# The experts' output taken out of PSUM by ScalarE and added to x by GpSimd, in the FFN iterations

### What does this kernel compute?

```python
x = x + tanh(g_xattn[0]) * wkv(layernorm(x), ctx)                  # a scan over time
x = x + tanh(g_ffn[0])   * ffn(layernorm(x))                       # Hadamard, silu gate, 1024 wide
x = x + tanh(g_xattn[1]) * attention(layernorm(x), ctx, mask)
x = x + tanh(g_ffn[1])   * experts(layernorm(x))                   # top 1 of 8, rank 64

def experts(x):
    prob = softmax(x @ Wg.T)                                       # (tokens, 8)
    gate = argmax(prob)
    h = einsum('nd,erd->ner', x, A) * one_hot(gate)[:, :, None]
    return einsum('ner,eor->no', h, Bw) * 4.0 * prob[gate]
```

### What does the change do?

In iterations with an FFN (2 to 7) two ScalarE activations copy `up_p0`, scaled by `mcoef`, to a new SBUF tile `y_s`, and GpSimd adds it to x in one operation of 128x512. The last two iterations keep `combine` on VectorE. The ScalarE copies stand behind the copy of `n4h` and before the norm; GpSimd's add stands at the end of its iteration. TensorE waits at the end of an iteration for the copies, VectorE waits for them before it writes `mcoef` again, and the store waits for GpSimd.

```diff
# SyncE
-                    sp.wait_ge(S["out_dve"], after("out_dve", "x4_1", g))
+                    if ffn:
+                        sp.wait_ge(S["out_pool"], after("out_pool", "x4", g))
+                    else:
+                        sp.wait_ge(S["out_dve"], after("out_dve", "x4_1", g - (GROUPS - 2)))
# GpSimd, end of an iteration
+                if last and ffn:
+                    pool.wait_ge(S["out_act"], after("out_act", "y_1", i - 2))
+                    pass_wait(pool, pool_passed, i)
+                    nc.gpsimd.tensor_tensor(xg(i - 2), xg(i - 2), y_s[:, :, :].rearrange("p b d -> p (b d)"), ALU.add)\
+                        .then_inc(S["out_pool"], 1)
# ScalarE, between the copy of n4h and the norm
+                if last and ffn:
+                    act.wait_ge(S["out_pe"], after("out_pe", "y", i - 2))
+                    act.wait_ge(S["moe_dve"], after("moe_dve", "coef", i - 2))
+                    pass_wait(act, act_passed, i)
+                    for b in range(GB):
+                        nc.scalar.activation(y_s[:, b, :], up_p[0][:, b * D:(b + 1) * D], ACT.Copy,
+                                             scale=mcoef[:, b:b + 1]).then_inc(S["out_act"], 1)
# VectorE
-                if last and (ffn or not att):
+                if last and not ffn and not att:
                     combine()
...
                     dve.wait_ge(s, after("moe_dve", "rinv", g))
+                    if last and ffn:
+                        dve.wait_ge(S["out_act"], after("out_act", "y_1", i - 2))
                     nc.vector.tensor_scalar(mcoef, mrinv, tg4, None, ALU.mult).then_inc(s, 1)
# TensorE, end of an iteration with an FFN
+                if last:
+                    pe.wait_ge(S["out_act"], after("out_act", "y_1", e))
```

More of the change, by code:

```diff
@@ L65 @@
     out_pe="y",
+    out_act="y_0 y_1",
+    out_pool="x4",
     out_dve="x4_0 x4_1",
@@ L190, in flamingo_kernel @@
         ranked = sb("ranked", [P, GB, EXPERTS])
+        y_s = sb("y_s", [P, GB, D])
         onehot = sb("onehot", [P, GB, EXPERTS], bf16)
```

### What does the profiler show before the change?

The page is one execution under the profiler, slowest core; times in us unless marked ns, Lnnn a source line. Parts: engine busy times, 40 slices in busy tenths (PEclk is TensorE's granted clock), DMA queues, the critical chain, the costliest instruction groups (busy, mean ns, idle before and its releaser), DMA issues.

```text
span 284.6 us, 6102 instructions
## 1 busy us (share of the span) xinstructions
PE 252.7 (89%) x2030; PEld 196.8 (69%) x2030; DVE 216.0 (76%) x541; ACT 156.1 (55%) x347; POOL 141.5 (50%) x139
## 2 busy tenths in 40 slices
PE   0699999669967999999999999999999999998864
PEld 0245766558846877787869787878797879886642
DVE  3788989767987897789788978897889876555441
ACT  3766586277626942594259525952595258425340
POOL 2479984655842593159315941494149414320402
PEclk9999999999999999999999999999999999999799
DMA  6999100000000000100000000000000010000000
GB/s 202 410 436 414 69 1 0 2 0 1 2 0 3 0 0 2 39 0 0 0 37 0 0 0 37 0 0 0 37 0 0 0 39 0 2 0 37 2 37 37
DMA packets 3344, 13.14 MB, mean 46 GB/s; under 512 B 633, under 2 KB 1017, under 8 KB 2562
## 3 DMA queue, kind: packets, MB, share of 16 engines
q1 hardware_dynamic: 3330, 12.96, 11.6%
HBM read 10.87 MB, written 2.10 MB: 46 GB/s over the span
## 4 chain that ended last, share of the span: by engine, by line
issue 27%; POOL 23%; PE 20%; DVE 16%; ACT 10%; POOLq 1%; DMA 1%; ACTq 0%; DVEq 0%
POOL h_h L411 6%; PE gate_p L1110 6%; POOL rstd L337 5%; PE down_p L1209 5%; DVE rden L774 3%; ACT n L500 3%; PE up_p L1110 3%; POOL y_t L364 2%; POOL ev L351 2%; POOL hm_h L440 2%; DVE st L728 2%; POOL num L357 2%; ACT tanh_g L593 2%; POOL bfly L273 1%; DVE z_g L916 1%
## 5 line engine op out<-in xcount | busy, mean ns | idle before, releaser
L500 ACT ACTIVATE n<-x_all,shift,rstd 128x256 f32 (+1 forms) x64 | 34.8, 593 | 58.2 <-DVE shift L751 47.5
L337 POOL TENSOR_TENSOR rstd<-var,neg_half 128x2 f32<-128x2 f32 x32 | 22.4, 701 | 71.4 <-DVE var L739 65.0
L1110 PE MATMUL gate_p<-n2h,gate_h 128*128 128x256 f16 x384 | 47.1, 273 | 1.8 <-DVE n2h L931 1.8
L1209 PE MATMUL down_p<-down_h,h_h 128*128 128x256 f16 x384 | 46.4, 273 | 2.0 <-DVE down_h L885 1.6
L1110 PE MATMUL up_p<-n2h,up_h 128*128 128x256 f16 x384 | 47.1, 273 | 0.0
L1209 PEld LDWEIGHTS down_p<-down_h,h_h 128*128 128x128 f16 x384 | 36.4, 98 | 10.6 <-ACT h_h L582 2.1
L411 POOL TENSOR_TENSOR h_h<-h_f,h_h 128x512 f16<-128x512 f32 x32 | 37.0, 1158 | 12.6 <-ACT h_h L582 12.6
L1110 PEld LDWEIGHTS gate_p<-n2h,gate_h 128*128 128x128 f16 x384 | 36.5, 98 | 7.7 <-issue 3.0
L1110 PEld LDWEIGHTS up_p<-n2h,up_h 128*128 128x128 f16 x384 | 36.8, 98 | 6.7 <-issue 1.8
L440 POOL TENSOR_TENSOR hm_h<-raw_gate,hm_h 128x512 f16<-128x512 f32 x16 | 18.5, 1160 | 24.7 <-ACT hm_h L606 24.7
L593 ACT ACTIVATE tanh_g<-gate_p,small 128x256 f32<-128x256 f32 x64 | 26.8, 473 | 7.2 <-PE gate_p L1110 7.0
(11 more groups left out here) (202 smaller groups left out, 414.4 us busy)
## 6 DMA issues: line engine op xcount, KB each, us to landing
c_all<-ctx_tok SPq DMA_DIRECT2D x1, 2048.0 KB, 22.9
out_tok<-x_all SPq DMA_DIRECT2D x8, 256.0 KB, 2.0
x_all<-x_tok SPq DMA_DIRECT2D x1, 1792.0 KB, 15.6
v_all<-ctx_chan SPq DMA_DIRECT2D x1, 1792.0 KB, 19.6
raw_gate<-w_gate_t SPq DMA_DIRECT2D x1, 1024.0 KB, 7.7
raw_up<-w_up_t SPq DMA_DIRECT2D x1, 1024.0 KB, 9.7
raw_down<-w_down_t SPq DMA_DIRECT2D x1, 1024.0 KB, 11.8
a_w<-a_t SPq DMA_DIRECT2D x1, 512.0 KB
```

Of the source, the lines that this page charges most:

```text
L337: nc.gpsimd.tensor_tensor(rstd[k][:, :], var[k][:, :], neg_half[:, :], ALU.pow)\
L500: nc.scalar.activation(dst[:, b, :], src(b), ACT.Identity, bias=shift[k][:, b:b + 1], scale=rstd[k][:, b:b + 1])\
L1110: o = nc.tensor.matmul(dst, lhs(a), rhs(b), start=first and n == 0, stop=last and n == 2)
L1209: o = nc.tensor.matmul(down_p[:, b * D:(b + 1) * D], h_h[a][:, m, b * T:(b + 1) * T], down_h[w][:, m, :], start=a == w == m == 0, stop=(a, ...
```

### How fast was the old version?

| | us |
|---|---|
| median of 3 runs (287.02 to 288.8) | 287.46 |
| the profiled execution | 286.4 |
| its span | 284.6 |
| TensorE matmuls busy | 252.7 (89%) |
| VectorE busy | 216.0 (76%) |
| ScalarE busy | 156.1 (55%) |
| GpSimd busy | 141.5 (50%) |

### What did the forecast say?

The prediction took TensorE to set the pace in FFN iterations, busy 28.13 of 28.70 us. It summed 287.46 + 0.75 (five boundaries) + 0.3 (the last) to about 288.5 us and predicted 288.4, range 286.8 to 290.0.

### What happened to the run time?

Run time went up by 1.0%.

The changed kernel takes 290.63 us (median of 7 runs, 289.97 to 293.11) against 288.56 us for the kernel before in the same sessions (287.02 to 289.36). The ratio is 1.0105, with a 95% interval of 1.0061 to 1.015: 1.8 to 4.3 us more. The two medians lie only 2.07 us apart, the means of the seven runs of each (291.24 and 288.20 us) 3.04 us, as the ratio says. The profiled execution took 290.52 us, with a span of 288.7 us against 284.6.

What follows compares the result with a forecast made beforehand.

Steps and rivals of the forecast that it cites:

- GpSimd's add falls into its idle stretch: End of each FFN iteration: the new GpSimd add, near 1.27 us, runs while GpSimd is idle; no cost counted.
- ScalarE's copies: Ahead of the norm: two copies, about 0.9 us, lose about 0.15 us at five boundaries, about 0.3 at the last.
- the sum: Prediction's reckoning: matmuls start 198.56, copies end near 201.05; losses 0.75 us at five boundaries plus 0.3 at the last.
- The gain of 0.17 us from an earlier choice: Choice of expert, some 0.5 us earlier without VectorE's two sums, ends TensorE's 0.17 us wait before the one-hot transposes.

### Why was the prediction wrong?

It said 288.4 us, within 286.8 to 290.0, a loss of 0.3%; the kernel took 290.63 us at the median, a loss of 1.05% by the ratio of the runs. That the direction was right is mostly luck: the loss came from a term that the prediction had put at nothing.

**The main cause.** GpSimd's new add, 1.27 us long, starts just as VectorE comes to `ranked`, the third operation of the choice of expert, and VectorE stands until the add is done: 1.29 us for an operation that took 0.175 us. This passes through the one-hot and `mcoef` (the experts' scale) to the next iteration's first FFN matmuls, and each iteration of the loop takes 29.35 us in place of 28.70. Measured from each iteration's last experts' matmuls to the next one's, the five boundaries between FFN iterations took 2.9 us more: 0.63 to 0.66 us each, but 0.36 at the first, where the kernel before was late itself. The sixth, into the last two iterations, took another 0.5 us. Together that is 3.4 us, within the measured 1.8 to 4.3. It is shown from both sides. With the add started after the choice of expert and nothing else changed, `ranked` took 0.17 us, an iteration 28.69 us, and the kernel 0.9995 times as long as before (0.9963 to 1.0027). With such an add on scratch tiles put into the kernel before, `ranked` took 0.91 us, an iteration 29.47 us, and the kernel 1.0155 times as long (1.01 to 1.0211).

**The step that failed: "GpSimd's add falls into its idle stretch".** GpSimd was idle there and nobody waited for its result for long; that much was true. But the stretch was looked at on GpSimd alone, and not for what VectorE does in it. `ranked` has both tensor inputs in SBUF, and it waits for the add. VectorE operations beside such an add that have one input in SBUF, or one there and one in PSUM, kept their times: `diff` (logits less the largest) 0.17 us, the low part of `n2h` (the FFN's input) 0.69 us, the norm's statistics 0.74 us for two. The Trainium skill has this on the page "SBUF — State Buffer", in the section "Who interferes with whom": a VectorE instruction with two SBUF inputs contends with a GpSimd instruction that reads SBUF, and the order of issue decides which of the two blocks. The trace agrees for the adds: `ranked` ends 0.04 us after the add, in both kernels where they meet. One other meeting, of `shift` and `rstd`, went otherwise in the traces (0.16 us, no stall; its lines stand below), and there the measurement decides. The case of VectorE first and GpSimd waiting is shown by no run here.

**The trace of the kernel before had it.** Among 26 executions of the norm's `shift`, a VectorE operation on two elements per partition with both inputs in SBUF, the median was 160 ns and the largest 2077. The view of `shift`, and the timeline of the kernel before at its longest execution and at another operation, show what they ran beside:

```profile
L751 DVE SCALAR_TENSOR_TENSOR shift<-mv,rstd x26: 151/160/2077, 62.0 to 268.6; 128x2 f32<-128x2 f32 x26
```

```profile
83.62 2.13 POOL L420 TENSOR_TENSOR b_h<-b_w,b_h 128x1024 f16<-128x1024 f32 x1
83.68 2.08 DVE L751 SCALAR_TENSOR_TENSOR shift<-mv,rstd 128x2 f32<-128x2 f32 x1 [0.15 <-POOL rstd L337]
...
53.21 1.89 POOL L403 TENSOR_SCALAR mask_b<-mask_u 1x2048 bf16<-1x2048 uint8 x1
53.62 1.49 DVE L903 TENSOR_TENSOR unsc<-moe_norm 128x1 f32<-128x1 f32 x1
```

Both VectorE operations end with GpSimd's, within 0.02 us. A minimum and a maximum beside the mean would have shown it before any run.

The same trace has one meeting without a stall:

```profile
61.94 0.70 POOL L337 TENSOR_TENSOR rstd<-var,neg_half 128x2 f32<-128x2 f32 x1
62.01 0.16 DVE L751 SCALAR_TENSOR_TENSOR shift<-mv,rstd 128x2 f32<-128x2 f32 x1 [1.97 <-POOL rstd L337]
```

GpSimd's `rstd`, with two elements per partition, had been running for 0.07 us by the trace, and `shift` still took its 0.16 us and not 0.6. So two SBUF inputs beside a running GpSimd operation do not always mean a stall to its end. All the stalls seen were beside GpSimd operations on 512 elements per partition or more; what sets the limit is open.

**ScalarE's copies, predicted to cost 0.15 us at each boundary between FFN iterations and 0.3 us at the last one: the first did not come, the second did.** The pair ended 2.51 us after the start of the last experts' matmuls, where the sum had 2.49, and the norm behind it started 0.11 us later than before. But with the copies in place and no add an iteration took 28.70 us, as before: slack took the delay. At the last boundary, with the add put later, the way from the last experts' matmuls to the attention's first was 5.55 us against 5.26, the 0.3 us of the sum. It hardly shows in the time, as the next point gives 0.3 us back.

**The gain of 0.17 us from an earlier choice: nothing in the form predicted, and 0.3 us once.** With the add out of the way the one-hot was ready about 0.7 us ahead of its transposes, and the 0.17 us in front of their weight load was still in the trace, put down to whichever VectorE operation had ended last. The matmuls there had no idle time. It was not a wait for VectorE. So taking 0.88 us per iteration from VectorE was worth almost nothing in most iterations: TensorE is busy 28.12 of 28.69 us, and what little it idles does not end on the two sums. Only at the first boundary did TensorE wait behind VectorE's chain. From the last experts' matmuls to the first FFN matmuls it took 6.00 us in the kernel before and 5.68 us with the add put later:

```profile
112.10 1.47 PE L1298 MATMUL up_p<-b_h,hm_h 128*128 128x256 f16 x12
118.10 1.48 PE L1110 MATMUL gate_p<-n2h,gate_h 128*128 128x256 f16 x12 [0.27 <-DVE n2h L931]
```

```profile
112.74 1.47 PE L1321 MATMUL up_p<-b_h,hm_h 128*128 128x256 f16 x12
118.42 1.48 PE L1133 MATMUL gate_p<-n2h,gate_h 128*128 128x256 f16 x12
```

### What carries over to other kernels?

Before work is moved to an idle GpSimd, look up what VectorE runs at that moment, and which of it reads two tensors from SBUF; a long GpSimd operation can then hold it for the whole of what is left of it, on whatever chain VectorE is serving. Put such an operation where VectorE's inputs come from PSUM or are single, even at the price of another wait: here one wait more gave back the whole 1%. And when an operation's duration varies in a trace while its shape does not, line up its longest executions with the other engines before planning.

### What was not expected of the hardware?

The stall shows as busy time. VectorE's busy time per iteration rose from 24.35 to 24.72 us while two sums, 0.88 us as a pair, had been taken from it, and came to 23.69 us with the add put later. A GpSimd operation need not span the partitions to do it: in the kernel before one on a single partition (1x2048, 1.89 us) went with a VectorE operation on one element per partition that took 1.49 us and ended with it.
